# A new order of the opening, the rank product behind the last unit, and unread products between two rows of experts

## What was changed

Five things. The first sequence has its own path: its two tiles of x come with a DMA of their own, q and k are projected into two banks, split and stored one after the other, and its query rows are loaded in nine pieces by two queues. The rows of both stacks stand in another order, those of one DMA three partitions apart. x comes in four pieces (2, 4, 10 and 16 tiles); the statistics of the last 16 tiles move into bodies 0 to 2. In the body, `rank` is issued behind the last unit and the projection of v. In slots 5 to 16, `keep_awake` issues one and two products of 128x128 with 128x256 whose result nobody reads. The diff, cut:

```diff
+    FIRST, SOON = TPS, 8 * TPS
 ...
+        def first_bank(w):
+
+            return sc_ps[:, w, 0:S]
 ...
         def load_keys(eng, c, r):
             for i in range(NPART):
-                rows = slice(NPART * i * DH, NPART * (i + 1) * DH)
-                eng.dma_start(kst[r][rows, :, :], scratch[r % 2][1].rearrange("a d h s -> (a d) (h s)")).then_inc(stack_loaded[r], 16)
-
-        def load_queries(eng, c, r):
+                eng.dma_start(kst[r][i:KS:NPART, :, :], scratch[r % 2][1].rearrange("a d h s -> (a d) (h s)")).then_inc(stack_loaded[r], 16)
+
+        def load_queries(eng, c, r, lo=0, hi=NPART * NPART):
             for i in range(NPART):
-                for a in range(NPART):
-                    rows = slice((NPART * i + a) * DH, (NPART * i + a + 1) * DH)
+                for a in range(max(0, lo - NPART * i), min(NPART, hi - NPART * i)):
+                    rows = slice(NPART * a * DH + i, NPART * (a + 1) * DH, NPART)
 ...
-                if isinstance(c, int) and c == 0:
-                    pe.wait_ge(wqk_loaded, 32)
                 nc.tensor.matmul(mix_ps[:, bank_of(c), 0:S], t["wq0"][:], xnT[r][:], start=True, stop=True)
                 nc.tensor.matmul(mix_ps[:, bank_of(c), S:2 * S], t["wk0"][:], xnT[r][:], start=True, stop=True).then_inc(qk_done, 1)
+
+            def project_first():
+                pe.wait_ge(xnT_ready, 1)
+                pe.wait_ge(wqk_loaded, 32)
+                nc.tensor.matmul(first_bank(0), t["wq0"][:], xnT[0][:], start=True, stop=True).then_inc(q_done, 1)
+                nc.tensor.matmul(first_bank(1), t["wk0"][:], xnT[0][:], start=True, stop=True).then_inc(qk_done, 1)
 ...
                 transpose_x(0, 0, 0)
+                project_first()
                 transpose_x(1, 1, 0)
-                project_qk(0, 0)
                 project_qk(1, 1)
 ...
                     logits(b, g, 1)
-                if at == "D":
-                    rank(g)
                 next_units(11)
                 if s2:
                     project_v(b + 1, after, b, projected)
+                if at == "D":
+                    rank(g)
                 values(b, r, 2)
                 values(b, r, 3)
 
 ...
+            def first_halves():
+                act.wait_ge(q_done, 1)
+                nc.scalar.copy(parts[0][:, 0, 0, :], first_bank(0)).then_inc(q_part1, 1)
+                act.wait_ge(qk_done, 1)
+                nc.scalar.copy(parts[0][:, 1, 0, :], first_bank(1)).then_inc(part1_ready, 1)
 ...
-                standard_deviations(1, slice(0, EARLY))
+                standard_deviations(1, slice(0, FIRST))
                 copy_xT(0, 0)
+                standard_deviations(2, slice(FIRST, EARLY))
+                first_halves()
                 copy_xT(1, 1)
-                first_part(0, 0)
+                act.wait_ge(q_stored, 16)
+                load_queries(act, 0, 0, 4)
                 first_part(1, 1)
                 copy_xT(2, 2)
-                stack_free(act, 0, 0, 0)
-                load_queries(act, 0, 0)
+                first_part(2, 2)
                 act.wait_ge(vaug_ready, 6)
                 take_v(0, 0)
-                first_part(2, 2)
-                standard_deviations(2, slice(EARLY, NT))
+                standard_deviations(3, slice(EARLY, SOON))
+                stack_free(act, 1, 1, 0)
+                load_queries(act, 1, 1, 4)
                 copy_mT(0, 0)
 ...
+            def first_residuals():
+                for w, done, ready, split in ((0, q_part1, q_resid, q_part2), (1, part1_ready, resid_ready, part2_ready)):
+                    dve.wait_ge(done, 1)
+                    nc.vector.tensor_tensor(resid[:, w, :], first_bank(w), parts[0][:, w, 0, :], ALU.subtract).then_inc(ready, 1)
+                    dve.wait_ge(ready, 1)
+                    nc.vector.tensor_copy(parts[0][:, w, 1, :], resid[:, w, :]).then_inc(split, 1)
+                dve.wait_ge(part2_ready, 1)
+                nc.vector.tensor_tensor(parts[0][:, 1, 2, :], resid[:, 1, :], parts[0][:, 1, 1, :], ALU.subtract).then_inc(parts_ready, 1)
 ...
-                for va in vaug:
-                    nc.vector.memset(va[:], 0.0).then_inc(vaug_ready, 1)
-                dve.wait_ge(vaug_ready, 2)
-                for va in vaug:
-                    for i in range(2):
-                        nc.vector.memset(va[:].rearrange("p s (g i) w -> p (s g) i w", i=2)[:, :, i, (DH + 1) * i + DH:(DH + 1) * i + DH + 1], 1.0).then_inc(vaug_ready, 1)
-                dve.wait_ge(x_early, 16)
-                token_stats(0, EARLY, 1)
-                scales(1, 0, EARLY)
-                normalise(0)
-                normalise(1)
-                residual(0, 0)
-                normalise(2)
-                residual(1, 1)
-                dve.wait_ge(x_rest, 16)
-                token_stats(EARLY, (EARLY + NT) // 2, 0)
-                residual(2, 2)
-                token_stats((EARLY + NT) // 2, NT, 1)
-                scales(2, EARLY, NT)
-                nc.vector.scalar_tensor_tensor(out=offset[:, EARLY:NT], in0=mean[:, EARLY:NT], scalar=-1.0, in1=rstd[:, EARLY:NT],
-                                               op0=ALU.mult, op1=ALU.mult).then_inc(offset_ready, 1)
                 nc.vector.memset(t["nothing"][:], 0.0)
                 nc.vector.memset(t["pads"][:], 0.0)
                 nc.vector.memset(t["tables"][-1][:], 0.0)
+                dve.wait_ge(x_first, 16)
+                token_stats(0, FIRST, 1)
+                scales(1, 0, FIRST)
+                normalise(0)
+                dve.wait_ge(x_early, 16)
+                token_stats(FIRST, EARLY, 1)
+                scales(2, FIRST, EARLY)
+                first_residuals()
+                normalise(1)
+                normalise(2)
+                residual(1, 1)
+                dve.wait_ge(x_soon, 16)
+                token_stats(EARLY, SOON, 1)
+                residual(2, 2)
+                variances(3, EARLY, SOON)
                 for k in range(NU):
                     reduce_unit(0, k)
+                    if k == 3:
+                        inverses(3, EARLY, SOON)
                 split_max(0)
 ...
-                next_units(9, 10, 11)
+                next_units(9, 10)
+                if b < NB - 1:
+                    if not b:
+                        dve.wait_ge(x_rest, 16)
+                    token_stats(SOON + 6 * b, min(SOON + 6 * b + 6, NT), b == NB - 2)
+                if b == NB - 1:
+                    variances(4, SOON, NT)
+                next_units(11)
 ...
+                pool.wait_ge(q_part2, 1)
+                nc.gpsimd.tensor_tensor(parts[0][:, 0, 2, :], resid[:, 0, :], parts[0][:, 0, 1, :], ALU.subtract).then_inc(q_parts, 1)
+                for va in vaug:
+                    nc.gpsimd.memset(va[:], 0.0).then_inc(vaug_ready, 1)
+                pool.wait_ge(vaug_ready, 2)
+                for va in vaug:
+                    for i in range(2):
+                        nc.gpsimd.memset(va[:].rearrange("p s (g i) w -> p (s g) i w", i=2)[:, :, i, (DH + 1) * i + DH:(DH + 1) * i + DH + 1], 1.0).then_inc(vaug_ready, 1)
+                for c in range(1, LEAD):
                     other_parts(c, c)
 ...
                 xv = dram["x"].rearrange("(t p) d -> p t d", p=P)
-                sp.dma_start(x[:, 0:EARLY, :], xv[:, 0:EARLY, :]).then_inc(x_early, 16)
+                sp.dma_start(x[:, 0:FIRST, :], xv[:, 0:FIRST, :]).then_inc(x_first, 16)
+                sp.dma_start(x[:, FIRST:EARLY, :], xv[:, FIRST:EARLY, :]).then_inc(x_early, 16)
                 for name in ("wq0", "wk0"):
                     sp.dma_start(t[name][:], dram[name]).then_inc(wqk_loaded, 16)
-                sp.dma_start(x[:, EARLY:NT, :], xv[:, EARLY:NT, :]).then_inc(x_rest, 16)
+                sp.dma_start(x[:, EARLY:SOON, :], xv[:, EARLY:SOON, :]).then_inc(x_soon, 16)
                 for name in ("wv0", "wo0"):
                     sp.dma_start(t[name][:], dram[name]).then_inc(wvo_loaded, 16)
-                store_parts(0, 0)
-                store_parts(1, 1)
+                for w, ready, stored in ((0, q_parts, q_stored), (1, parts_ready, parts_stored[0])):
+                    sp.wait_ge(ready, 1)
+                    sp.dma_start(scratch[0][w].rearrange("a d h s -> (d h) a s"), parts[0][:, w, :, :]).then_inc(stored, 16)
+                sp.wait_ge(q_stored, 16)
+                load_queries(sp, 0, 0, 0, 4)
                 stack_free(sp, 0, 0, 0)
                 load_keys(sp, 0, 0)
-                sp.wait_ge(stack_loaded[0], 16 * LD)
-                load_stack(1, 1)
-                store_parts(2, 2)
-                for name in ("wr0", "wr1", "wq1", "wkv1", "wo1", "cst", "tri", "ids"):
+                sp.dma_start(x[:, SOON:NT, :], xv[:, SOON:NT, :]).then_inc(x_rest, 16)
+                for name in ("wr0", "wr1", "wq1", "wkv1", "wo1"):
+                    sp.dma_start(t[name][:], dram[name]).then_inc(consts_loaded, 16)
+                store_parts(1, 1)
```

(54 more changed lines are left out.)

## The program it belongs to

```python
def reference(x, ...):                          # x: 16 sequences of 256 tokens, 128 features, f32
    x = x + attention(layernorm(x))             # 16 heads of 8 features, causal softmax
    x = x + experts_top2(layernorm(x))          # 8 experts 128 -> 512 -> 128, relu, top 2, softmax gate
    x = x + linear_attention(layernorm(x))      # K'V of each sequence, then Q (K'V), inner width 64
    x = x + experts_top1(layernorm(x))          # 8 experts 128 -> 512 -> 128, relu, top 1, gate
    return x
```

## The kernel as it stood

| | before |
|---|---|
| median of three runs | 620.13 us |
| profiled execution, its own time | 618.61 us |
| its span | 616.5 us |
| TensorE busy (share of the span) | 516.2 us (84%) |
| VectorE busy | 458.3 us (74%) |
| ScalarE busy | 363.5 us (59%) |
| GpSimd busy | 339.1 us (55%) |
| moved | 69.44 MB, 113 GB/s |
| mean granted clock | 0.922 |

### One profiled run, no edit

One profiled execution on the slowest core, in us unless ns is written; L12 is line 12 of the kernel. 1 busy time (PEld: TensorE's weight loads), 2 busy tenths in 40 slices (PEclk: granted clock), 3 DMA queues, 4 the chain that ended last, 5 costly groups with the idle time before them and its releaser, 6 DMA issues.

```text
span 616.5 us, 15252 instructions
## 1 busy us (share of the span) xinstructions
PE 516.2 (84%) x4916; PEld 441.4 (72%) x4931; DVE 458.3 (74%) x1295; ACT 363.5 (59%) x984; POOL 339.1 (55%) x459
## 2 busy tenths in 40 slices
PE   3169999999889988897499999998996664879995
PEld 2137667677667766674389999998995553779995
DVE  5565777977998799767398796554998887887662
ACT  2114566866576657464266776665776755656663
POOL 2104444444456664566776777777863844465555
PEclk9766999999999999897789999999998766799998
DMA  6663444444454453416442433222783212545320
GB/s 159 128 134 85 108 116 105 106 105 107 104 109 117 125 122 79 112 32 232 147 103 60 108 97 91 83 82 80 214 305 100 80 53 86 142 158 144 97 69 17
DMA packets 59531, 69.44 MB, mean 113 GB/s; under 512 B 9241, under 2 KB 50657, under 8 KB 57148
## 3 DMA queue, kind: packets, MB, share of 16 engines
q1 hardware_dynamic: 51744, 53.01, 33.7%
q0 software_dynamic: 7168, 14.77, 7.2%
q10 hardware_dynamic: 540, 0.69, 0.6%
HBM read 45.31 MB, written 23.67 MB: 112 GB/s over the span
## 4 chain that ended last, share of the span: by engine, by line
PE 31%; DVE 6%; issue 3%; ACT 3%; DMA 3%; POOL 2%; SPq 2%; DVEq 1%; POOLq 0%; ACTq 0%
PE h_ps_e L1868 13%; PE y_ps_e L1880 13%; PE xT_ps_e L1856 2%; DMA xt_e<-expert_queues 1%; POOL expert_rows L1287 1%; DVE x L1497 1%; PE h_ps_e L1937 1%; ACT hT_e L1712 1%; POOL expert_queues L1139 1%; DVE xn_e L1526 1%; SPq L1367 1%; DVEq L1418 1%; ACT L1727 1%; ACT rxr L1774 1%; DVE stats L1501 1%
## 5 line engine op out<-in xcount | busy, mean ns | idle before, releaser
L624 DVE TENSOR_REDUCE mx<-max_ps 128x2 f32<-128x512 f32 (+1 forms) x192 | 127.0, 687 | 48.7 <-PE max_ps L277 47.0
L1712 ACT ACTIVATE hT_e<-h_ps_e,wb_e 128x128 f32<-128x128 f32 x448 | 121.9, 389 | 26.2 <-PE h_ps_e L1868 25.4
L1868 PE MATMUL h_ps_e<-xT_e,wb_e 128*128 128x128 f32 x896 | 113.3, 281 | 2.4 <-ACT hT_e L1712 1.0
L1880 PE MATMUL y_ps_e<-wb_e,hT_e 128*128 128x128 f32 x896 | 109.3, 275 | 2.8 <-DVE yt_e L1437 2.8
L1868 PEld LDWEIGHTS h_ps_e<-xT_e,wb_e 128*128 128x128 f32 x896 | 107.8, 196 | 4.3 <-issue 2.3
L1880 PEld LDWEIGHTS y_ps_e<-wb_e,hT_e 128*128 128x128 f32 x896 | 104.5, 192 | 3.1 <-DVE yt_e L1437 3.0
L462 ACT ACTIVATE pT<-sc_ps 128x1024 f32<-128x1024 f32 x64 | 65.5, 1023 | 55.6 <-PE sc_ps L305 55.5
L1287 POOL DMA_INDIRECT expert_rows<-yt_e,go_e x72 | 78.7, 1093 | 29.5 <-issue 17.9
L1424 DVE COPY wb_e<-wpack 128x1156 f32 x112 | 83.5, 787 | 8.9 <-issue 5.1
L870 POOL TENSOR_TENSOR turn<-eps 128x1 f32<-128x1 f32 x64 | 13.0, 203 | 138.8 <-ACT pT L462 138.8
L58 POOL DMA_INDIRECT expert_queues<-rxr,rseats x64 | 66.2, 1034 | 19.6 <-issue 16.9
(11 more groups left out here) (286 smaller groups left out, 974.3 us busy)
## 6 DMA issues: line engine op xcount, KB each, us to landing
wpack<-in_wpack SPq DMA_DIRECT2D x2, 4112.0 KB, 14.9
parts_scratch<-parts SPq DMA_DIRECT2D x16, 384.0 KB, 3.0
xt_e<-expert_queues SPq DMA_DIRECT2D x40, 129.0 KB
xt_e<-expert_queues SPq DMA_DIRECT2D x72, 64.5 KB
wpack<-parts_scratch SPq DMA_DIRECT2D x24, 192.0 KB
kst<-parts_scratch SPq DMA_DIRECT2D x24, 192.0 KB
qst<-parts_scratch SPq DMA_DIRECT2D x72, 64.0 KB
wpack<-parts_scratch SPq DMA_DIRECT2D x63, 64.0 KB
```

The lines of the kernel that those rows point to most:

```text
L624: nc.vector.reduce_max(mx[:, s, h0:h0 + n], max_ps[:, (k + 1) % 2, :].rearrange("p (h k) -> p h k", h=n), axis=AX.X).then_inc(unit_reduced, 1)
L1712: last = nc.scalar.activation(hT[i % 2][:, s, c, :], h_ps[h_bank(i)][:, s, c * RT:(c + 1) * RT], ACT.Relu, bias=wb[i % 4][:, s, FF + c:FF ...
L1868: last = nc.tensor.matmul(h_ps[h_bank(i)][:, s, c * RT:(c + 1) * RT], wb[i % 4][:, s, c * P:(c + 1) * P], xT[i % 2][:, s * RT:(s + 1) * RT ...
L1880: last = nc.tensor.matmul(y_ps[i % 2][:, s * D:(s + 1) * D], hT[i % 2][:, s, c, :], wb[i % 4][:, s, FF + FC + c * D:FF + FC + (c + 1) * D] ...
```

## Forecast, written ahead of the run

It took a chain through memory, no engine, to set the opening's end, and VectorE to be nearly full between the experts. Sum: 620.1 - 7 (opening) - 1 (rank product) - 0.5 (unread products) = 611.6 us, range 606.5 to 617.

## Measured

The kernel now needs 0.69% less time.

The changed kernel took 616.42 us (median of 12 runs, 615.22 to 618.47), the kernel before 621.36 us in 12 runs beside it: a ratio of 0.9931, interval 0.9907 to 0.9955. On another occasion, with 12 more runs of it and 23 of the kernel before, the ratio was 0.9965 (0.9940 to 0.9990). Ratios and intervals are worked out from the fast runs alone, while the medians are of all runs, so the two can differ a little. So the change makes the kernel faster, by 0.35 to 0.7% (2 to 4 us), and not by the 8.5 us that were forecast.

A forecast was written before the change was run, and what follows sets the result against it.

The forecast's parts named there:

- The opening brings 7 us: Opening: first stack landing 8 to 9 us earlier, second near 38 us instead of 44; 7 us gained.
- the way in which the opening could lose: Second stack no earlier, behind rest of x and constants; unread products delay twelve slots some 0.3 us each: 622 us.
- The statistics moved into the loop cost nothing, since VectorE has slack: Loop: the moved statistics go to VectorE, which has slack there; counted as nothing.
- The rank product moved back brings 1 us: Loop, behind the last unit: frees units that waited 1.1 us, twice; 1 us gained.
- The unread products bring 0.5 us: Slots between the experts: clock is 0.50 at the stage's end and the first expert tile pays; 0.5 us gained.
- the spread of the rows: Opening, first stack: with less beside it and its rows spread, landing at 22 to 24 us; no separate size.

## Afterwards

### Why the prediction was wrong in its size

The main cause of the measured gain is the order of the stack rows, and only that was shown to bring time. Put alone into the kernel before, it took 615.11 us, a ratio of 0.9914 (0.9881 to 0.9948); the whole change in the runs beside it took 617.85 us, 0.9965 (0.9940 to 0.9990). Taken out of the changed kernel, it left 627.18 us, 1.3% slower than the kernel before. With its rows three partitions apart a transfer moves the same packets in less of the engines' time (29.7% instead of 33.7% of the span, for the same 53.01 MB), the first unit begins at 27.1 instead of 31.8 us, and the second stack is ready when TensorE comes to it. The Trainium skill gives a reason, in "SBUF — State Buffer", section "Door 1: The DMA port swizzle": DMA bandwidth depends on how many of the 16 ports the partitions of a transfer reach. By the table there 24 neighbouring partitions reach 6 ports and 24 that stand three apart reach 10; 8 neighbouring ones reach 2, and three apart 6. The runs agree with the direction; no run here shows the ports themselves.

The forecast was 7 us for the opening, nothing for the statistics moved into the loop, 1 us for the rank product and 0.5 us for the unread products. Two of these steps failed with a number that shows it: of the 7 us 3.0 to 3.5 were there when the first sequence was done, and the statistics that were to cost nothing took 2.3 us of them back. Leads are read at ScalarE's copy of the attention's result (oT), one for each sequence. The steps, one by one:

- *The opening brings 7 us.* This term failed. Its first part was right: it put the first unit at 22 to 24 us, and it came at 23.7, though the first stack was asked for at 13.38 us and not at 12.5 to 13. It put the second stack near 38 us; TensorE used it from 39.84 us, after 3.97 us of waiting. At the first copy of oT the lead was 3.5 us in one profile and 3.0 in another. The kernel before with nothing but the new row order had 3.2 us there. So at this point all the rest of the new opening (its own path for the first sequence, x in four pieces, queries before keys) was worth about nothing: it brings the first unit 3.4 us earlier still (27.09 to 23.70 us), the second stack, behind x and the constants, leaves 1.5 us of that (41.71 to 40.24 us), and 0.3 us are left at the copy. The products ran at half speed until 51.3 us in the one and 52.0 in the other, so that a head start before that moment found the slow products whatever its size; that this is where the last 1.2 us went was not tested.
- *It named the way in which the opening could lose*, the rest of x and the constants ahead of the second stack, but counted on the bytes alone. What counts is also SyncE, which issues in order: with the old row order in the changed kernel, the issue of two small constants took 10.43 us, the second stack's first unit began at 49.34 us, later than before the change, and the time was 627.18 us. With the second stack put ahead of x and the constants, its unit began at 35.18 us, but the rows with the maxima then stood behind the constants, TensorE waited 3.05 us for those, full speed came at 54.6 us instead of 51.3, and the time was 616.58 us, no better.
- *The statistics moved into the loop cost nothing, since VectorE has slack.* This step was wrong. VectorE had slack (15.0 of 20 us busy from 60 to 80 us before the change), but the moved work stands ahead of a body's last reduction, and TensorE waits for the maxima behind it (3.0 us in four waits between 56 and 130 us, none before the change). The lead shrank from 3.5 to 1.2 us by the fifth oT copy, and from 3.0 to 0.7 in a second profile; with most of the statistics done while TensorE waited for the second stack one of the four waits was left and the lead went from 4.4 to 3.2, and with the row order alone it didn't shrink. The marks put the cost of the statistics at 2 us; the medians of the runs are too wide to confirm it.
- *The rank product moved back brings 1 us.* The wait of 1.1 us that it was read from is gone, but in the same body TensorE then waits 1.8 us for VectorE before the last unit, where it waited 0.2; a wait of 1.5 us in the next body is gone in turn. From the seventh to the ninth oT copy, the first two bodies that this touches, it comes to a gain where the clock stayed full: 31.97 us in the kernel with the second stack put ahead, 31.94 in the one without unread products and 32.80 in the one with the old row order, against 33.45 us before and 33.52 with the row order alone. In the changed kernel the clock fell to 0.50 in that stretch, and it took 34.28 us. From the 11th to the 13th copy no gain is seen (35.01 us before, 33.03 with the row order alone, 32.22 to 35.08 with the product moved). It was not undone alone, so 1 us is neither shown nor refuted.
- *The unread products bring 0.5 us.* Without them the kernel took 616.81 us, which can't be told from 616.42 or 617.85 with them. They did raise the granted clock of the slots, from 0.69 to 0.92, but bought no time there, where VectorE was busy 9.48 of 10 us (490 to 500 us, before and after), and the clock was at its lower level again when the second experts began, after TensorE had stood 3.19 us for their first tile: their first 16 products took 3.58 us (3.78 before the change).

So the direction was right, and the sum was two to four times too large (8.5 us against 2 to 4): 7 us for the opening where 3 to 3.5 were there at its end, a 2 us cost booked as zero, and 1.5 us of small gains that no run confirms. That 616.42 us lies inside the range of 606.5 to 617 is its slow edge; the second set of runs, 617.85 us, is outside. What the forecast mentioned in half a sentence, the spread of the rows, is what carries the gain, and the rest of the change together brought nothing on top of it that these runs show.

### What to carry to other kernels

When a change bundles a cheaper transfer with a new order of the work, try the cheaper transfer alone first: here the spread rows alone took 615.11 us and the bundle 617.85 us. A chain that is shortened at its head gives only what its next link allows: look which transfer the second round waits for, and what stands ahead of it in the issuing engine's program, small constants too. Slack of an engine gives no cover to work that is put ahead of an instruction that another engine waits for; put it where the engine itself waits.

### What the runs showed of the hardware that was not expected

- The order of the partitions in a transfer is worth 0.9 to 2% of this kernel in two settings (0.9914 of the kernel before when added; 1.0134 instead of 0.9931 or 0.9965 when taken away), with the bytes the same. It makes the issue dearer: three loads of 24 rows take 2.24 us of SyncE instead of 1.12, nine of 8 rows 5.78 instead of 3.00.
- The granted clock of the profile read 1.00 in every stretch of the changed kernel's first 60 us, but its products took the time of the lower level up to 51.3 us: four products of a unit with 128 rows of keys took 0.63 us at 42.92 us and 0.39 us at 59.07 us. In the kernel before, four such products took 0.63 us at 46.99 us, at a granted clock of 0.50. So in the first stretch of an execution the durations have to be read, and the two mean clocks, 0.922 and 0.956, can't be compared. The Trainium skill says in "TensorE: Matmul & The Clock Gate", section "Part 1: The HAM clock gate", that the array starts at 1.2 GHz and that activity releases it. By that section, the durations agree and the granted clock of these stretches doesn't.
- In the opening TensorE was busy without a break from 39.84 us on in the changed kernel, and full speed came 11.5 us later; in the kernel without unread products, with the same instructions there, it came 3.8 us after its start at 39.35. In the kernel before it had come for a while at 35.4 us, 3.6 us after the first unit, and gone again at 38.8. With the early moment the first oT copy came at 55.38 us instead of 59.33. Three of four profiles of this opening have the late moment; how often the early one comes, and whether the end of an execution moves as far as that copy, no run shows.
